# A vision layer with a long convolution and routed experts on one core: columns of the kernel table first, spectrum sums on GpSimd, three low halves moved

## The chip, the cores and the metric

The kernel runs on one core of a Trainium2 chip. The time is the device time of one execution in microseconds; a core's instructions run on TensorE (PE), VectorE (DVE), ScalarE (ACT), GpSimd (POOL) and the queues of SyncE (SP), each in its own program order, held together by semaphores.

## What is computed

```python
h = tok(x)                                  # three patch levels (1, 2, 4), Hilbert order, fused to 192: (8, 256, 192)
h = concatenate([cls_tok, h], axis=1)       # (8, 257, 192)
# attention stand-in: a long convolution along the sequence
dA = softplus(log_delta)[:, None] * (A_real + 1j * A_imag)
K  = einsum('dn,dnl->dl', C * (exp(dA) - 1) / A * B_mat, exp(dA * l)).real
h  = h + irfft(rfft(layernorm(h), n=2L) * rfft(K, n=2L))[:, :L]
# routed feed-forward: 8 experts, the best 2 of each token
p, i = top_k(softmax(layernorm(h) @ w_gate), 2)
h  = h + sum_k p_k * gelu(layernorm(h) @ w_fc[i_k]) @ w_proj[i_k]
```

The batch is 8, the model width 192, the hidden width 768. Everything is float32 at the interface.

## The kernel before, in words

The order of every engine's work is written out by hand; there is no scheduler. Engines meet through counting semaphores: `wait_ge(s, n)` holds an engine until the semaphore has reached n, and everything behind it in that engine's program waits too.

**Tables of K.** The kernel K of the convolution is a product of two tables, `ytab` (offset within 8 steps) and `xtab` (32 multiples of 8 steps, for 192 columns). `xtab` comes in four parts of 8 rows: ScalarE fills each part with envelopes and makes its sines in `xe[k]`, and VectorE multiplies the two (`part_done(k)`, L976, 1536 elements each). TensorE then forms K in 48 groups of 4 columns (L1452), each group reading its 4 columns of all four parts, behind `xtab_ready`. VectorE adds the needed diagonal pieces into `kd` (L1044 to L1048), TensorE regroups it (L1464), and after a transform (L1473) it stands in `khat`.

**Tokens.** The patches of level 0 are gathered by GpSimd in two halves (L598). TensorE transposes each half (`turn_level0`, L1410), fuses it (`fused`, L1424), and ScalarE copies the result into `h` (L756). Statistics of `h` are made by VectorE (`bn_stats`, `bn_aggr`), the power of -1/2 by GpSimd (`root(n)`, L605, in a fixed order of eleven), and the first normalised pair of images by VectorE (`first_norm`, L1008). SyncE loads pieces of the expert weights for a bound of their size (`bound_load`), then the two transform tables `fwd` and `inv`, then the gate weights.

**Spectrum.** The eight images go in four pairs c. For each, TensorE's `transform(c)` (L1487) gives the real and imaginary spectrum in PSUM in two halves f. VectorE's `products(c, f)` makes four products with `khat` (L1135 to L1138: two into `yhat`, two into the buffer `cross`) and two sums (L1140, L1142) that finish the complex product in `yhat`. TensorE's `inverse(c)` (L1533) goes back. `second_stats(c)` on VectorE adds the result to `h` (L1149) and makes the second statistics; GpSimd makes the root; VectorE `mean_times_root` (L1067) releases ScalarE's `second_norm(c)` (L821) and its cast (L832). GpSimd makes the low part of that cast (`x_low`, L616 and L617).

**Logits.** For each pair TensorE transposes the normalised rows (`turn_x`, L1508), ScalarE copies them (`x_turned`, L837), TensorE makes logit strips (L1517), ScalarE copies them (`strips`, L843), TensorE turns them back (`logits_back`, L1524) and VectorE copies them (`pair_logits`, L1164). `beside(n)` (L1356) is n products whose result nobody reads. Behind the last pair VectorE picks the two experts of each token (from L1227), ScalarE makes an Exp (L880), and VectorE computes each row's place; the rows go to HBM (L571) and GpSimd gathers them per block (L629).

**Expert weights.** The weights are cut into 24 units, three per expert (two of `w_fc`, one of `w_proj`). SyncE loads a unit into a room, ScalarE makes its rounded float16 half (`high_parts`, L801), VectorE the remainder (`low_parts`, L1096), which waits for `piece_high` of the same unit and counts `piece_low`. A room is loaded again only when `piece_low` says that its former unit is done. In ScalarE's program the halves 3, 4 and 5 stand here:

```python
            x_turned(0)
            second_norm(1)
            strips(0)
            high_parts(3, 4, 5)
            second_norm(2)
            x_turned(1)
```

In SyncE's program unit 11 (expert 3's third) is loaded behind the routed rows and waits for `piece_low` 6, low half 5; the loads of expert 4 stand behind it.

**Blocks.** Forty blocks of 128 routed rows follow: gather, copy, first product (L1620), Gelu (L886), transposes (L1643), second product (L1630, L1635), scatter with addition.

Of the kernel before, what the change touches and what calls it, by code (L numbers as in the profile page):

```python
# [30 lines left out]
ALU = mybir.AluOpType  # L31
# [4 lines left out]
B, CH, IMG = 8, 3, 64  # L36
D = 192
EMB = 64
GP = 16
# [7 lines left out]
XP = 8  # L47
# [22 lines left out]
READY_UNITS = 11  # L70

# [117 lines left out]
def vit_layer(nc, t, out):  # L189

    with ExitStack() as ctx:
# [306 lines left out]
        def _(sp):  # L498
# [32 lines left out]
            for n in range(8, 2 * BOUND_PIECES):  # L531
                bound_load(n)
            sp.dma_start(fwd[:, :, :], t["fwd"]).then_inc(four_in, 16)
# [52 lines left out]
        def _(pool):  # L586
# [20 lines left out]

            pool.wait_ge(edge_zero, 3)
            for n in range(6):
                root(n)  # L610

# [9 lines left out]
            for k in range(B // 2):  # L621
                root(7 + k)
                x_low(k)
# [275 lines left out]
        def _(dve):  # L899
# [73 lines left out]
            def part_done(k):  # L973
                dve.wait_ge(xenv_ready, k + 1)
                dve.wait_ge(xsin_ready, k + 1)
                v.tensor_tensor(xtab[:, k * XP:(k + 1) * XP], xtab[:, k * XP:(k + 1) * XP], xe[k],  # L976
                                ALU.mult).then_inc(xtab_ready, 1)
# [44 lines left out]
            v.tensor_copy(z_shared[ROW0:P, :], ps[ROW0:P, 6, 0:D]).then_inc(zs_sb, 1)  # L1022
            dve.wait_ge(zs_sb, 1)
# [5 lines left out]
            part_done(0)  # L1029
            part_done(1)  # L1030
            part_done(2)
            part_done(3)

            for b in range(B):
# [7 lines left out]
            dve.wait_ge(kps_ready, 1)  # L1042
            k_all = pf[:, 2048:2048 + D * TB].rearrange("p (g a c) -> p g a c", c=CG, a=TA)
            own.link(v.tensor_scalar(kd, k_all[:, :, :, 0], C["cmask"][:, 0:1], None, ALU.mult))  # L1044
            for c in range(1, CG - 1):
                own.link(v.scalar_tensor_tensor(out=kd, in0=k_all[:, :, :, c], scalar=C["cmask"][:, c:c + 1], in1=kd,
                                                op0=ALU.mult, op1=ALU.add))
            v.scalar_tensor_tensor(out=kd, in0=k_all[:, :, :, CG - 1], scalar=C["cmask"][:, CG - 1:CG], in1=kd,  # L1048
                                   op0=ALU.mult, op1=ALU.add).then_inc(ksb_ready, 1)
# [78 lines left out]
            def products(c, f):  # L1128

                n = 2 * c + f  # L1130
                dve.wait_ge(uhat_ps, n + 1)
                re, im = (ps[:, 2 * f + k, 0:2 * D].rearrange("p (b d) -> p b d", b=2) for k in range(2))
# [6 lines left out]
                own.sync()  # L1139
# [582 lines left out]
```

## Time and profile before

| | |
|---|---|
| median of 3 runs | 335.48 us (333.14 to 336.66) |
| the profiled execution, own time | 335.33 us |
| its span | 333.5 us |
| TensorE, VectorE, ScalarE, GpSimd busy | 85%, 68%, 53%, 52% of the span |
| granted TensorE clock, mean | 0.925 of full |
| block loop | from 157.5 us to the end |

The profile is of one execution. The span runs from its first instruction to its last; the execution's own time is 1.8 us longer. Times in views are microseconds from the span's start. A row of a timeline gives the start, the length, the engine, the line of the kernel, what it writes and reads, and in brackets how long the engine stood idle before it and what released it.

### The profile page before, as it was taken

Reading aid. Unit: us, or ns where it says so; the run is one execution under the profiler, and the core shown is the slowest. Engines: PE = TensorE matmul, PEld = TensorE weight load, DVE = VectorE, ACT = ScalarE, POOL = GpSimd, SP = SyncE. Lnnn points to the kernel's source line nnn. Section 1 sums busy time; section 2 is a strip of 40 time slices with the busy share of each in tenths; the row PEclk is TensorE's granted clock in tenths of the full one; section 3 lists DMA queues with packets and bytes.
Section 4 is the critical chain, followed back from the end, with each engine's and each line's share of the span. In section 5 each row is a group of like instructions: output and inputs, shape, how many; then the busy total and the mean of one; then the engine's idle time right before and its main releaser. Section 6 shows DMA issues by size and latency. Waiting matters only on the chain.

```text
span 333.5 us, 7370 instructions
## 1 busy us (share of the span) xinstructions
PE 282.4 (85%) x2480; PEld 219.0 (66%) x2480; DVE 227.0 (68%) x518; ACT 176.5 (53%) x271; POOL 173.6 (52%) x149
## 2 busy tenths in 40 slices
PE   0295999799999998148798999999999999999950
PEld 0295858695555655147576788888878888877840
DVE  3899998759979956999898944444455544544430
ACT  5899975245243477920688744444444444444420
POOL 4777777202020336205377666666666667666431
PEclk9996569799999999757999999999999999999995
DMA  6878276600055503663995223232332323322200
GB/s 187 278 159 326 70 256 222 242 2 0 3 169 162 143 24 104 183 198 87 326 343 112 31 41 52 42 51 44 52 50 36 43 43 46 53 42 26 23 0 0
DMA packets 22960, 35.59 MB, mean 107 GB/s; under 512 B 5206, under 2 KB 16332, under 8 KB 22926
## 3 DMA queue, kind: packets, MB, share of 16 engines
q1 hardware_dynamic: 13262, 26.77, 25.1%
q0 software_dynamic: 8960, 7.25, 14.1%
q10 hardware_dynamic: 704, 1.10, 1.0%
q8 instruction: 23, 0.38, 0.5%
q14 instruction: 11, 0.09, 0.1%
HBM read 29.52 MB, written 7.16 MB: 110 GB/s over the span
## 4 chain that ended last, share of the span: by engine, by line
PE 72%; ACT 9%; DMA 7%; DVE 6%; issue 3%; SPq 1%; POOL 1%; POOLq 0%; DVEq 0%
PE ps L1620 19%; PE ps L1635 11%; PE ps L1643 7%; PE ps L1533 6%; PE ps L1487 6%; PE ps L1630 6%; ACT wroom L678 2%; ACT wroom L689 2%; PE ps L1612 2%; DMA sroom<-x_rows,idx 2%; DMA sroom<-a_imag 2%; DMA out<-sroom,idx 2%; PE ps L1377 2%; DMA uroom<-w_proj 1%; PE ps L1452 1%
## 5 line engine op out<-in xcount | busy, mean ns | idle before, releaser
L638 POOL DMA_INDIRECT out<-sroom,idx x40 | 64.3, 1607 | 50.9 <-DVE sroom L1319 29.7
L1620 PE MATMUL ps<-wroom,sroom 128*128 x400 | 71.6, 326 | 3.6 <-issue 2.7
L1326 DVE SCALAR_TENSOR_TENSOR sroom<-ps,wsc,sroom 128x768 f16<-128x768 f32 x40 | 40.7, 1016 | 37.5 <-ACT sroom L890 37.5
L890 ACT ACTIVATE sroom<-ps,wsc 128x768 f16<-128x768 f32 x40 | 36.0, 901 | 50.3 <-PE ps L1643 50.3
L629 POOL DMA_INDIRECT sroom<-x_rows,idx x40 | 46.4, 1161 | 29.8 <-DVE idx L1294 17.9
L886 ACT ACTIVATE sroom<-ps,wsc 128x768 f32<-128x768 f32 x40 | 36.1, 902 | 42.4 <-PE ps L1620 42.4
L1620 PEld LDWEIGHTS ps<-wroom,sroom 128*128 128x128 f16 x400 | 38.3, 98 | 26.5 <-issue 5.4
L1635 PE MATMUL ps<-wroom,sroom 128*128 x480 | 46.5, 247 | 0.2 <-DVE sroom L1326 0.2
L605 POOL TENSOR_TENSOR rstd<-veps,mhalf 128x2 f32<-128x2 f32 (+3 forms) x11 | 10.4, 944 | 56.5 <-DVE veps L1016 56.5
L598 POOL DMA_INDIRECT sroom<-px,id_sb x32 | 34.6, 1081 | 9.8 <-issue 9.8
L1635 PEld LDWEIGHTS ps<-wroom,sroom 128*128 128x128 f16 x480 | 37.3, 97 | 3.4 <-issue 0.5
L1319 DVE TENSOR_SCALAR sroom<-ps,gate 128x192 f32<-128x192 f32 x40 | 16.7, 418 | 31.1 <-PE ps L1635 28.2
L1643 PE MATMUL ps<-cst,sroom 128*128 128x128 f32 x240 | 32.7, 273 | 0.0
L1630 PE MATMUL ps<-wroom,sroom 128*128 x240 | 26.6, 246 | 1.1 <-ACT sroom L890 1.1
L1643 PEld LDWEIGHTS ps<-cst,sroom 128*128 128x128 f32 x240 | 26.4, 141 | 0.0
L1533 PE MATMUL ps<-sroom,inv_sb 128*128 128x384 f32 x64 | 21.6, 489 | 0.0
L1487 PE MATMUL ps<-uroom,fwd_sb 128*128 128x384 f32 x64 | 21.4, 488 | 0.0
L1366 PE MATMUL ps<-wroom,sroom 128*48 128x128 f32 x64 | 8.9, 306 | 14.5 <-DVE wroom L951 14.5
L1630 PEld LDWEIGHTS ps<-wroom,sroom 128*128 128x128 f16 x240 | 19.5, 98 | 1.6 <-issue 1.3
L1366 PEld LDWEIGHTS ps<-wroom,sroom 128*48 128x48 f32 x64 | 8.4, 139 | 14.7 <-issue 14.4
L1487 PEld LDWEIGHTS ps<-uroom,fwd_sb 128*128 128x128 f32 x64 | 12.0, 190 | 8.3 <-issue 0.3
L1533 PEld LDWEIGHTS ps<-sroom,inv_sb 128*128 128x128 f32 x64 | 11.8, 190 | 8.1 <-issue 0.7
(275 smaller groups left out, 480.1 us busy)
## 6 DMA issues: line engine op xcount, KB each, us to landing
stage<-w_fc SPq DMA_DIRECT2D x5, 512.0 KB, 4.4
stage<-w_proj SPq DMA_DIRECT2D x5, 512.0 KB, 5.4
stage<-w_proj SPq DMA_DIRECT2D x4, 576.0 KB, 5.4
uroom<-w_fc SPq DMA_DIRECT2D x4, 512.0 KB, 5.9
uroom<-w_proj SPq DMA_DIRECT2D x4, 512.0 KB, 4.9
x_rows<-sroom SPq DMA_DIRECT2D x2, 800.0 KB
sroom<-w_fc SPq DMA_DIRECT2D x4, 384.0 KB, 4.6
sroom<-w_fc SPq DMA_DIRECT2D x8, 192.0 KB, 4.7
```

The costliest lines, as they stand in the source:

```text
L598: nc.gpsimd.indirect_dma_start(raw0[:, half, g * B * 3:(g + 1) * B * 3], None, t["px0"], bass.IndirectOffsetOnAxis(ap=id0[:, half * GP + g ...
L629: nc.gpsimd.indirect_dma_start(xs[:, r, :], None, x_rows, bass.IndirectOffsetOnAxis(ap=idx[:, i:i + 1].bitcast(U32), axis=0), bounds_check ...
L638: nc.gpsimd.indirect_dma_start(out_rows, bass.IndirectOffsetOnAxis(ap=idx[:, i:i + 1].bitcast(U32), axis=0), o_sb[:, i % O_RING, :], None, ...
L886: nc.scalar.activation(hs[:, par].rearrange("p (k n) -> p k n", k=2), ps[:, 0:2, 0:H // 2], ACT.Gelu_apprx_tanh, scale=fc_back).then_inc(h ...
L890: nc.scalar.activation(hh[:, par].rearrange("p (k n) -> p k n", k=2), ps[:, 2:4, 0:H // 2], ACT.Copy, scale=h_scale).then_inc(hh_ready, 1)
L1326: v.scalar_tensor_tensor(out=hl[:, par].rearrange("p (k n) -> p k n", k=2), in0=ps[:, 2:4, 0:H // 2], scalar=h_scale, in1=hh[:, par].rearr ...
L1487: ins = mm(ps[:, 2 * f + k, 0:2 * D], lhsT=fwd[:, m, kt * P:(kt + 1) * P], rhs=u[:, m, 2 * c:2 * c + 2, :], start=m == 0, stop=m == 1)
L1533: ins = mm(ps[:, y_bank(c) + lt, 0:2 * D], lhsT=inv[:, kt, lt * P:(lt + 1) * P], rhs=yhat[:, kt, 2 * c:2 * c + 2, :], start=kt == 0, stop= ...
L1620: ins = mm(ps[:, half, 0:H // 2], lhsT=x3[:, par, x * P:(x + 1) * P], rhs=fc16[:, bass.ds(e * H + (w * N_FC + half * (H // 2)), H // 2)], ...
L1630: mm(ps[:, 5 + par, 0:D], lhsT=hh[:, par, k * P:(k + 1) * P], rhs=pj16[:, bass.ds(e * HT * D + (N_PJ + k * D), D)], start=k == 0, stop=False)
L1635: ins = mm(ps[:, 5 + par, 0:D], lhsT=hidden[:, par, k * P:(k + 1) * P], rhs=pj16[:, bass.ds(e * HT * D + k * D, D)], start=False, stop=k = ...
L1643: ins = nc.tensor.transpose(ps[:, 2 + k // 3, (k % 3) * P:(k % 3 + 1) * P], hs[:, par, k * P:(k + 1) * P], ident)
```

## The change

1. **K by columns.** Each part of `xtab` is multiplied in two slices: the columns of the first 36 groups (144) and the remaining 48. The last columns of parts 0 and 1 are done before the addition L1026, then the first columns of all four, then the last columns of parts 2 and 3. TensorE waits for six slices before its first group and for eight at group 36. VectorE's reduction of K moves ahead of the statistics of the first half.
2. **Tables later.** SyncE waits for the second half of the gathered patches before it loads `fwd` and `inv`.
3. **Sums on GpSimd.** The two sums of each `products(c, f)` become `spectrum(c, f)` on GpSimd, set among its roots; from the second pair on, VectorE waits for the sums of the pair before (they read `cross`).
4. **Low halves.** `low_parts(3, 4)`, so far behind `pair_logits(2)`, and low half 5, so far behind the routing, stand behind `products(3, 1)`, ahead of `second_stats(2)`. ScalarE's program is unchanged.

```diff
+FIRST_GROUPS = 36
...
                 bound_load(n)
+            sp.wait_ge(raw0_in[1], 16 * GP)
             sp.dma_start(fwd[:, :, :], t["fwd"]).then_inc(four_in, 16)
             sp.dma_start(inv[:, :, :], t["inv"]).then_inc(four_in, 16)
...
+            def spectrum(c, f):
+
+                pool.wait_ge(prod_ready, 2 * c + f + 1)
+                yr, yi = (yhat[:, 2 * k + f, 2 * c:2 * c + 2, :] for k in range(2))
+                nc.gpsimd.tensor_tensor(yr, yr, cross[:, f, 0], ALU.subtract).then_inc(yhat_ready, 1)
+                nc.gpsimd.tensor_tensor(yi, yi, cross[:, f, 1], ALU.add).then_inc(yhat_ready, 1)
...
-            def part_done(k):
+            def part_done(k, cols):
                 dve.wait_ge(xenv_ready, k + 1)
                 dve.wait_ge(xsin_ready, k + 1)
-                v.tensor_tensor(xtab[:, k * XP:(k + 1) * XP], xtab[:, k * XP:(k + 1) * XP], xe[k],
-                                ALU.mult).then_inc(xtab_ready, 1)
+                part = xtab[:, k * XP:(k + 1) * XP, cols]
+                v.tensor_tensor(part, part, xe[k][:, :, cols], ALU.mult).then_inc(xtab_ready, 1)
+
+            first_cols, last_cols = slice(0, CG * FIRST_GROUPS), slice(CG * FIRST_GROUPS, D)
...
                 dve.wait_ge(uhat_ps, n + 1)
+                if c:
+                    dve.wait_ge(yhat_ready, 2 * (n - 2) + 2)
...
                 v.tensor_tensor(cross[:, f, 1], im, kr, ALU.mult).then_inc(prod_ready, 1)
-                own.sync()
-                v.tensor_tensor(yr, yr, cross[:, f, 0], ALU.subtract).then_inc(yhat_ready, 1)
-                dve.wait_ge(prod_ready, n + 1)
-                v.tensor_tensor(yi, yi, cross[:, f, 1], ALU.add).then_inc(yhat_ready, 1)
...
             products(3, 1)
+            low_parts(3, 4, 5)
             n2 = second_stats(2)
...
             pair_logits(2)
-            low_parts(3, 4)
...
-            low_parts(5, 6, 7)
+            low_parts(6, 7)
...
             pe.wait_ge(ytab_ready, 1)
-            pe.wait_ge(xtab_ready, 4)
+            pe.wait_ge(xtab_ready, 6)
             pe.wait_ge(zs_sb, 1)
             for g in range(NG):
+                if g == FIRST_GROUPS:
+                    pe.wait_ge(xtab_ready, 8)
```

VectorE between the table of `z` and the first pair's statistics, before (L976 the table multiplies, L1026 the addition for `zt`, L1036 and L1039 the statistics of the first half, L1044 to L1048 the reduction of K):

```order
L1026 TENSOR_TENSOR sroom<-ps,sroom 64x1536
L976 TENSOR_TENSOR wroom<-wroom 128x1536 x4
L1036 BN_STATS stats<-hroom 128x6 x8
L1039 BN_AGGR mv<-stats 128x2 x8
L1016 TENSOR_SCALAR veps<-mv 128x8
L1044 TENSOR_SCALAR wroom<-ps,cst 128x384
L1046 SCALAR_TENSOR_TENSOR wroom<-ps,cst,wroom 128x384 x2
L1048 SCALAR_TENSOR_TENSOR wroom<-ps,cst,wroom 128x384
```

and in the changed kernel (L998, L1051, L1069 and L1072, L1061 to L1065 are the same in its numbering):

```order
L998 TENSOR_TENSOR wroom<-wroom 128x8x48 x2
L1051 TENSOR_TENSOR sroom<-ps,sroom 64x1536
L998 TENSOR_TENSOR wroom<-wroom 128x8x144 x4
L998 TENSOR_TENSOR wroom<-wroom 128x8x48 x2
L1061 TENSOR_SCALAR wroom<-ps,cst 128x384
L1063 SCALAR_TENSOR_TENSOR wroom<-ps,cst,wroom 128x384 x2
L1065 SCALAR_TENSOR_TENSOR wroom<-ps,cst,wroom 128x384
L1069 BN_STATS stats<-hroom 128x6 x8
L1072 BN_AGGR mv<-stats 128x2 x8
L1039 TENSOR_SCALAR veps<-mv 128x8
```

The table multiplies are now eight in three places, and the reduction of K stands ahead of the statistics.

VectorE from the last pair's products to the third pair's second normalisation, before (L1135 to L1142 products and sums, L1149 the addition to `h`, L1164 a logits copy):

```order
L1135 TENSOR_TENSOR sroom<-ps,khat 128x384
L1136 TENSOR_TENSOR wroom<-ps,khat 128x384
L1137 TENSOR_TENSOR sroom<-ps,khat 128x384
L1138 TENSOR_TENSOR wroom<-ps,khat 128x384
L1140 TENSOR_TENSOR sroom<-sroom,wroom 128x384
L1142 TENSOR_TENSOR sroom<-sroom,wroom 128x384
L1149 TENSOR_TENSOR hroom<-hroom,ps 128x384 x2
L1153 BN_STATS stats<-hroom 128x6 x4
L1157 BN_AGGR mv<-stats 128x2 x4
L1016 TENSOR_SCALAR veps<-mv 128x2x2
L1164 COPY lg<-ps 128x2x16
L1067 SCALAR_TENSOR_TENSOR nmr<-mv,rstd 128x2x2
```

and now (L1162 to L1165, L1172, L1187, L1121):

```order
L1162 TENSOR_TENSOR sroom<-ps,khat 128x384
L1163 TENSOR_TENSOR wroom<-ps,khat 128x384
L1164 TENSOR_TENSOR sroom<-ps,khat 128x384
L1165 TENSOR_TENSOR wroom<-ps,khat 128x384
L1121 SCALAR_TENSOR_TENSOR wroom<-sroom,wsc,wroom 128x768 x2
L1121 SCALAR_TENSOR_TENSOR wroom<-stage,wsc,wroom 128x1152
L1172 TENSOR_TENSOR hroom<-hroom,ps 128x384 x2
L1176 BN_STATS stats<-hroom 128x6 x4
L1180 BN_AGGR mv<-stats 128x2 x4
L1039 TENSOR_SCALAR veps<-mv 128x2x2
L1187 COPY lg<-ps 128x2x16
L1092 SCALAR_TENSOR_TENSOR nmr<-mv,rstd 128x2x2
```

The two sums are gone, and three low halves stand between the last products and the third pair's addition.

GpSimd's arithmetic around the third and fourth pair, before (L605 roots, L616 and L617 the low parts of x):

```order
L605 TENSOR_TENSOR rstd<-veps,mhalf 128x2x2 x2
L616 TENSOR_TENSOR sroom<-sroom 128x2x2x64
L617 TENSOR_TENSOR sroom<-sroom 128x2x2x128
L605 TENSOR_TENSOR rstd<-veps,mhalf 128x2x2
L616 TENSOR_TENSOR sroom<-sroom 128x2x2x64
L617 TENSOR_TENSOR sroom<-sroom 128x2x2x128
```

and now (L607 roots, L614 and L615 the sums, L631 and L632 the low parts of x):

```order
L614 TENSOR_TENSOR sroom<-sroom,wroom 128x384
L615 TENSOR_TENSOR sroom<-sroom,wroom 128x384
L607 TENSOR_TENSOR rstd<-veps,mhalf 128x2x2
L614 TENSOR_TENSOR sroom<-sroom,wroom 128x384
L615 TENSOR_TENSOR sroom<-sroom,wroom 128x384
L614 TENSOR_TENSOR sroom<-sroom,wroom 128x384
L615 TENSOR_TENSOR sroom<-sroom,wroom 128x384
L631 TENSOR_TENSOR sroom<-sroom 128x2x2x64
L632 TENSOR_TENSOR sroom<-sroom 128x2x2x128
L607 TENSOR_TENSOR rstd<-veps,mhalf 128x2x2
L631 TENSOR_TENSOR sroom<-sroom 128x2x2x64
L632 TENSOR_TENSOR sroom<-sroom 128x2x2x128
```

The sums stand among the roots, and the first low part of x behind the last pair's sums.

## Rows read from the trace of the kernel before

**Rows 1.** TensorE's timeline: start us, us, engine, line, operation, count, idle before and releaser.

```profile
36.06 1.94 PE L1394 MATMUL ps<-cst,hroom 128*96 128x128 f32 x8
...
61.48 4.49 PE L1452 MATMUL ps<-wroom 128*32 128x128 f32 x96 [1.85 <-issue]
...
75.08 5.32 PE L1487 MATMUL ps<-uroom,fwd_sb 128*128 128x384 f32 x16
...
124.15 1.51 PE L1544 MATMUL ps<-sroom,cst 128*32 128x192 f32 x32
...
128.41 0.42 PE L1517 MATMUL ps<-sroom,wga 128*32 128x128 f32 x8 [0.63 <-ACT sroom L838]
...
129.12 1.18 PE L1356 MATMUL ps<-ltri,ones 128*128 128x128 bf16 x18
...
133.97 0.33 PE L1524 MATMUL ps<-cst,sroom 128*128 128x128 f32 x1
```

**Rows 2.** VectorE's timeline, same columns.

```profile
52.83 1.76 DVE L1026 TENSOR_TENSOR sroom<-ps,sroom 64x1536 f32<-64x1536 f32 x1 [1.04 <-ACT sroom L717]
...
54.62 6.76 DVE L976 TENSOR_TENSOR wroom<-wroom 128x1536 f32<-128x1536 f32 x4
...
66.04 0.62 DVE L1044 TENSOR_SCALAR wroom<-ps,cst 128x384 f32<-128x384 f32 x1 [1.68 <-PE ps L1452]
...
73.17 1.25 DVE L1008 TENSOR_SCALAR uroom<-hroom,mv,rstd 128x192 f32<-128x192 f32 x4 [0.82 <-POOL rstd L605]
...
111.37 1.49 DVE L1140 TENSOR_TENSOR sroom<-sroom,wroom 128x384 f32<-128x384 f32 x1
...
117.21 0.56 DVE L1149 TENSOR_TENSOR hroom<-hroom,ps 128x384 f32<-128x384 f32 x1 [0.55 <-PE ps L1533]
...
132.22 2.79 DVE L1096 SCALAR_TENSOR_TENSOR wroom<-sroom,wsc,wroom 128x768 f16<-128x768 f32 x2
...
136.43 0.30 DVE L1227 TENSOR_REDUCE rs<-lg 128x17 f32<-128x136 f32 x1
```

**Rows 3.** Stretches, all engines: busy us and instructions of each, TensorE's clock, DMA share, GB/s.

```profile
58.30:61.90 3.60, 1.05 (x24) 0.91 (x28) 3.60 (x5) 1.49 (x1) 0.56 (x1) 1.00 1.03 402
...
61.90:65.40 3.50, 3.50 (x78) 3.50 (x72) 2.39 (x16) 0.60 (x1) 0.89 (x1) 0.51 0.47 165
...
156.00:162.00 6.00, 3.14 (x22) 1.83 (x22) 5.34 (x11) 2.17 (x3) 4.74 (x4) 1.00 0.96 296
```

**Rows 4.** GpSimd's timeline.

```profile
64.51 1.68 POOL L605 TENSOR_TENSOR rstd<-veps,mhalf 128x8 f32<-128x8 f32 x1 [5.65 <-DVE veps L1016]
...
111.28 1.16 POOL L617 TENSOR_TENSOR sroom<-sroom 128x512 f16<-128x512 f32 x1
```

**Rows 5.** ScalarE's timeline.

```profile
118.12 1.75 ACT L801 ACTIVATE wroom<-sroom,wsc 128x768 f16<-128x768 f32 x2
...
121.33 1.86 ACT L821 ACTIVATE sroom<-hroom,nmr,rstd 128x192 f32<-128x192 f32 x4 [0.32 <-DVE nmr L1067]
...
124.26 0.60 ACT L837 ACTIVATE sroom<-ps 128x512 f32<-128x512 f32 x1 [0.19 <-PE ps L1509]
...
127.29 0.60 ACT L837 ACTIVATE sroom<-ps 128x512 f32<-128x512 f32 x1 [0.49 <-PE ps L1509]
...
128.62 1.86 ACT L821 ACTIVATE sroom<-hroom,nmr,rstd 128x192 f32<-128x192 f32 x4 [0.26 <-DVE nmr L1067]
...
140.30 0.22 ACT L880 ACTIVATE rs<-rs 128x17 f32<-128x17 f32 x1 [0.40 <-DVE rs L1237]
...
159.31 0.90 ACT L886 ACTIVATE sroom<-ps,wsc 128x768 f32<-128x768 f32 x1 [15.83 <-PE ps L1620]
```

**Rows 6.** Chain of waits in order of time, 153 to 163 us.

```profile
154.59 6.20 DMA sroom<-x_rows,idx
...
161.17 0.66 PE ps L1643 x6
```

**Rows 7.** The page's part 6, DMA issues: KB or count, median us to landing.

```profile
sroom<-x_rows,idx POOLq DMA_INDIRECT x40, 2.7
```

More of the change, by code:

```diff
@@ L606, in root @@
                                         ALU.pow).then_inc(rstd_ready, 1)
+            def spectrum(c, f):
[3 more added lines that the diff above has]
+                nc.gpsimd.tensor_tensor(yi, yi, cross[:, f, 1], ALU.add).then_inc(yhat_ready, 1)
             pool.wait_ge(edge_zero, 3)
-            for n in range(6):
+            for n in range(4):
                 root(n)
+            spectrum(0, 0)
+            root(4)
+            spectrum(0, 1)
+            spectrum(1, 0)
+            spectrum(1, 1)
+            root(5)
             def x_low(k):
@@ L620, in _ @@
             root(6)
-            for k in range(B // 2):
+            spectrum(2, 0)
+            spectrum(2, 1)
+            root(7)
+            spectrum(3, 0)
+            spectrum(3, 1)
+            x_low(0)
+            for k in range(1, B // 2):
                 root(7 + k)
@@ L1022, in _ @@
             v.tensor_copy(z_shared[ROW0:P, :], ps[ROW0:P, 6, 0:D]).then_inc(zs_sb, 1)
+            part_done(0, last_cols)
+            part_done(1, last_cols)
             dve.wait_ge(zs_sb, 1)
@@ L1028, in _ @@
                             bc(bc(z_shared[ROW0:P, :], 1, 2), 1, 4), ALU.add).then_inc(z_sb, 1)
[L1029 to L1032, printed above, removed]
+            for k in range(4):
+                part_done(k, first_cols)
+            part_done(2, last_cols)
+            part_done(3, last_cols)
+            dve.wait_ge(kps_ready, 1)
+            k_all = pf[:, 2048:2048 + D * TB].rearrange("p (g a c) -> p g a c", c=CG, a=TA)
+            own.link(v.tensor_scalar(kd, k_all[:, :, :, 0], C["cmask"][:, 0:1], None, ALU.mult))
+            for c in range(1, CG - 1):
+                own.link(v.scalar_tensor_tensor(out=kd, in0=k_all[:, :, :, c], scalar=C["cmask"][:, c:c + 1], in1=kd,
+                                                op0=ALU.mult, op1=ALU.add))
+            v.scalar_tensor_tensor(out=kd, in0=k_all[:, :, :, CG - 1], scalar=C["cmask"][:, CG - 1:CG], in1=kd,
+                                   op0=ALU.mult, op1=ALU.add).then_inc(ksb_ready, 1)
             for b in range(B):
@@ L1041, in _ @@
             half_root = root("half")
[L1042 to L1049, printed above, removed]
             def first_stats(c):
```

## The prediction

> **What bounds the kernel now.** I read the chain of waits first, then the timelines of TensorE, VectorE, ScalarE and GpSimd between 50 and 163 us, then the clock in stretches, and last the landing of the gathers. The change touches only what lies before the block loop, so the question is when the loop's second block starts. Three stages differ in what ends their waits. (1) From 59 to 75 us TensorE idles 1.85 us before the products of K (L1452) [rows 1]; the page calls that wait "issue", but the group starts 0.1 us after VectorE's last table multiply ends at 61.38 [rows 2]. These products run mostly at a granted clock of 0.51 [rows 3], and VectorE, GpSimd and VectorE then make the first normalisation that releases the transforms at 75.08 [rows 1, 2]. (2) From 75 to 123 us TensorE never idles; VectorE is as busy but is not waited for. (3) From 123 us TensorE, ScalarE and VectorE hand each other small pieces; TensorE gives the last logits at 133.97 [rows 1], but VectorE makes two low halves at 132.22 and begins the routing only at 136.43 [rows 2].
>
> **K by columns.** The four multiplies take 6.76 us [rows 2], 1.69 each for 1536 elements. Two slices of 48 columns (384 elements, about 0.47 each) go into the 1.04 us that VectorE now waits before L1026 [rows 2]; the four of 144 columns take about 1.27 each, so the first 36 groups are released at 59.8 and TensorE starts at 59.9, 1.6 earlier [rows 1, 2]. The two last slices (0.9) end at 60.7, long before group 36 needs them. The 0.2 us more that VectorE spends is hidden.
> The clock is worth as much. Before the fall TensorE was busy 1.05 of 3.60 us; in another stretch it was busy 3.14 of 6.00 and kept the full clock [rows 3]. With the gap reduced to some 0.25 us I expect no fall, and the 4.49 us [rows 1] of products to lose half of the 3.4 us or so at the low level: 1.8. The bounds are 0 and 1.9. So K would be 3.4 early, at 62.6.
> Next comes the second half's patch transposition, which needs the last gather of level 0; it waited among other loads while the DMA engines moved 402 GB/s [rows 3], and its copy was made only beside the products of K. The two tables (1 MB, 2.6 us at that rate) now stay behind it, so it should land near 61, under 2.5 us after its issue. The tables themselves, issued then, need under 8 us and are wanted at 72. The wait also holds back the two small gate loads behind them on SyncE's queue; the next work there was due at 90 us. If the gather were late, up to 1 us of this gain is gone.
> VectorE's reduction of K (four instructions like the one at 66.04 [rows 2], to 68.6) now stands ahead of the statistics of the first half (61.38 to 64.5, when GpSimd's root begins [rows 4]: 3.05 with the hand-over taken off). It is 3.4 early too: 62.6 to 65.2, statistics to 68.15, the next pair's to 69.2. But GpSimd's root of eight columns (1.68 us [rows 4]) starts only at 68.2, the next root ends at 70.6, and the normalisation (1.25) at 71.9. TensorE, ready at 71.7, starts the transforms at 72.0: **-3.05 us**, of which the moved statistics took back 0.4. Without the clock's part it is -1.1.
>
> **Sums on GpSimd.** Sixteen additions of 384 elements leave VectorE, some 7.5 us in all (an addition of that size takes 0.56 us, L1149 [rows 2], less the overlap with its neighbour). But TensorE does not wait for VectorE here, and I credit nothing. On GpSimd the nearest row is 512 elements in 1.16 us [rows 4]; by size 0.9 each, 1.8 a pair; the bounds are 0.5 and 1.2. The last pair's sums would end about 111.8 and TensorE wants them at 114.8; that is the nearest call, and at 1.2 each it still holds. New waits on VectorE (the buffer of crossed products) are met a step earlier.
> The price could be on VectorE. L1140, with two operands in SBUF, took 1.49 us, against the 0.56 of L1149, while GpSimd ran its L617 [rows 2, 4], and ended 0.4 us after it. The Trainium skill ("SBUF - State Buffer", SBUF: two separate sides) says so: the pair of ports that the two engines share is an exclusive lock for a whole instruction, and it stops a VectorE instruction with two SBUF inputs. By that rule the remaining products, which read PSUM and one SBUF operand, run free, and the row of L1140 agrees. Only the tiny L1067 and the low halves meet the lock, and there the slack of stage 2 covers it.
>
> **Three low halves behind the last products.** This is what decides. Low half n waits for high half n, and ScalarE makes halves 3, 4 and 5 only after its copy of the first logit strips, from 118.12 to 121.01 [rows 5]; that copy hangs on TensorE and nothing of it is moved. Shifted by -3.05 they end at 116.0, 116.9 and 118.0. VectorE, free at 109.9, stands until 116.05, makes low halves until 119.4 (the third begins at 118.0 and takes 1.4), and only then adds the third pair's result. Queued behind are the two sums, their statistics, the root and the third normalisation. The second sum ended at 117.77 [rows 2]; now it ends at 119.4 + 1.0 = 120.4. The normalisation began 3.56 us after it (121.33 [rows 5]), so now at 123.95. From there every step waits for the one before. It and its cast take 2.7, so ScalarE's copies of the turned x begin at 126.7 instead of 124.26; 3.03 later the next copies (127.29 less 124.26), 129.7; 1.07 later the fourth normalisation, 130.7 against 128.62 [rows 5]. The last logits come at 136.1, +2.1 against before; relative to the shift that is **+5.15**.
> The two low halves at 132.22 are gone: VectorE's routing starts 0.6 after the last logits begin instead of 2.45, **-1.9**, at 136.65.
> ScalarE's iota, high halves and table load follow its last strips and had 0.40 us to spare before the Exp [rows 5]. They are 2.1 late, so Exp ends 1.7 late and VectorE resumes 1.55 late: **+1.3**. So far +1.5.
>
> **The clock in the new gap.** TensorE finishes the last positions at 125.7 - 3.05 = 122.8 [rows 1] and has nothing until the copies end at 127.8: idle 5 us. After the 2.5 us of idling in the 3.6 before 61.9 it was at 0.51 [rows 3], so I expect 1.2 GHz from about 127 on. Transposes: 8 in 1.94 us at the low level [rows 1], one in 0.22, against six in 0.66 [rows 6], one in 0.11; two groups of eight are on the path: +1.75. Eighteen warming products took 1.18 [rows 1]; if they double like the transposes, less their constant end: +0.9. Two groups of logit strips, 0.35 per eight [rows 1], have no row at the low level; between 0.15 and 0.7 each group of sixteen, I take 0.4: +0.8. Together **+3.4**; from 1 (the clock comes back early) to 4.5 (it stays low to the last strips).
>
> **The gathers.** The second gather was 6.20 us under way [rows 6] against a median of 2.7 [rows 7], because SyncE, held by low half 5 behind the routing, then issued the loads of several units at once (the DMA engines were busy 0.96 of 156 to 162 us [rows 3]). With low half 5 done early, the loads of units 11 to 14 go out behind the routed rows, in an idle stretch, 1.9 MB or 5 us. Then the transposes of the hidden rows (161.17 [rows 6]), which stand behind that gather on TensorE, wait only for the Gelu, which ended at 160.2 [rows 5]; and VectorE, without low half 5, makes the first block's copy some 0.4 sooner, so 159.9: **-1.3**. The bounds are 0 and -1.3.
>
> **The sum.** -3.05 + 5.15 - 1.9 + 1.3 + 3.4 - 1.3 = +3.6. The profiled execution took 335.33 us (span 333.5), 0.15 below the median of the runs shown, so the forecast is 339.0, 1% above that median, with an own range of 336.5 to 341.
>
> **Rivals.**
> (a) The clock does not fall in the new gap, or comes back soon after work resumes. For: at 3.14 of 6.00 us busy it held. Against: five idle microseconds are more than the gap that made it fall at 62. Then +0.2 to +1.5: 336.0.
> (b) The late stage has slack that I do not see, so that VectorE's halves are free and only the removed ones count: -3.05 - 1.9 - 1.3 and no clock fall, up to the Exp's limit: about 330.5, faster. For: TensorE alone carried stage 2, and one normalisation is only one of four. Against: ScalarE waited 0.32 us for that normalisation and then 0.19 for TensorE [rows 5], so there was next to no slack.
> (c) K stays at the low level, or the gather is late. The place is 60 to 72 us, the price 2 us, decided by whether the clock is below 1.0 there: 341.0. For: it fell exactly there. Against: the gap is a seventh of what it was.
> (d) The port lock is wider than the rows show and also stops the statistics or small scalars of VectorE, 16 additions of 0.9 us against 7.5 us saved: up to +7 us on an engine with about 4 of slack in that stage: 342. The Trainium skill's page above, which names only instructions with two SBUF inputs or in a two-port mode, leaves this improbable.
> (e) The early unit loads collide with the routed rows' store and delay the first gather; this adds at most 1.5 in the main case.
>
> **How the numbers follow.** Main case 0.50, (a) 0.20, (b) 0.13, (c) 0.10, (d) and (e) 0.07. A measurement of this kernel tells about 1% (3.4 us) from no change, and the main case straddles that edge: of it I count a little over half as slower by over 1%. With (c), (d) and (e), slower is 0.45; the rest of the main case and (a) give 0.42 within 1%; (b) gives 0.13 faster. The range takes in (a), (c) and part of (b): 332.5 to 341.5.
>
> **What would show it.** Right: K's products start at 59.9 at clock 1.0 and the first transform at 72; sums on GpSimd of 0.9 us, products of VectorE unchanged; VectorE idle for 6 us before L1121 (the low halves) with ScalarE's copy as releaser; third normalisation at 124; a TensorE gap of 5 us with the clock at 0.5 behind it; routing at about 140, and a second gather under 4 us. Wrong: no idle of VectorE there, full clock between 127 and 138, or a first transform after 73.5.

## The result and the profile after

The changed kernel takes 340.61 us (median of 6 runs, 338.2 to 342.1) against 335.22 for the kernel before on the same chip: ratio 1.0158, 95% interval 1.0128 to 1.0188, so it is slower by 4.3 to 6.3 us, or 1.6%. The profiled execution has a span of 339.2 us against 333.5, 5.7 more. These are the rows that answer to those of before.

TensorE's timeline of the changed kernel in the K stage: start, length, engine, line, what it writes and reads, count, idle before.

```profile
54.86 4.41 PE L1447 MATMUL ps<-sroom 128*128 128x192 f32 x16 [2.18 <-issue]
...
60.22 2.83 PE L1477 MATMUL ps<-wroom 128*32 128x128 f32 x96
...
72.56 5.40 PE L1512 MATMUL ps<-uroom,fwd_sb 128*128 128x384 f32 x16 [0.25 <-issue]
```

K's products start 1.26 us earlier than before and take 2.83 us in place of 4.49 [rows 1]; the first transform starts 2.52 earlier. TensorE does not idle ahead of L1477: it is itself a little late, because L1447 took 4.41 us (how little, and at which clock, the run with K alone shows below).

VectorE's timeline of the changed kernel, from the last pair's products to the third normalisation's input:

```profile
110.13 0.55 DVE L1165 TENSOR_TENSOR wroom<-ps,khat 128x384 f32<-128x384 f32 x1
116.63 1.95 DVE L1121 SCALAR_TENSOR_TENSOR wroom<-sroom,wsc,wroom 128x768 f16<-128x768 f32 x2 [5.96 <-ACT wroom L822]
118.60 1.42 DVE L1121 SCALAR_TENSOR_TENSOR wroom<-stage,wsc,wroom 128x1152 f16<-128x1152 f32 x1
119.94 1.01 DVE L1172 TENSOR_TENSOR hroom<-hroom,ps 128x384 f32<-128x384 f32 x2
...
123.87 0.62 DVE L1092 SCALAR_TENSOR_TENSOR nmr<-mv,rstd 128x4 f32<-128x4 f32 x1 [1.04 <-POOL rstd L607]
```

The first row's operation is the last of the products; then VectorE stands idle for 5.96 us. What released it was ScalarE's high half. ScalarE's timeline shows the other side:

```profile
109.60 0.60 ACT L858 ACTIVATE sroom<-ps 128x512 f32<-128x512 f32 x1 [6.12 <-PE ps L1534]
...
115.50 0.28 ACT L864 ACTIVATE sroom<-ps 128x128 f32<-128x128 f32 x1 [2.21 <-PE ps L1542]
115.67 1.75 ACT L822 ACTIVATE wroom<-sroom,wsc 128x768 f16<-128x768 f32 x2
117.32 1.24 ACT L822 ACTIVATE wroom<-stage,wsc 128x1152 f16<-128x1152 f32 x1
124.53 1.86 ACT L842 ACTIVATE sroom<-hroom,nmr,rstd 128x192 f32<-128x192 f32 x4 [5.96 <-DVE nmr L1092]
```

The high halves (L822) stand behind the strip's copy at 115.50. The third normalisation (L842) starts at 124.53, 3.20 us after that of before [rows 5], although the first transform was 2.5 us early. Twice in this piece ScalarE waits 6 us: the first wait, ahead of 109.60, is where the high halves could have been made.

TensorE's timeline over the gap, with the last logits as the last row:

```profile
122.08 1.51 PE L1569 MATMUL ps<-sroom,cst 128*32 128x192 f32 x32
128.28 0.66 PE L1542 MATMUL ps<-sroom,wga 128*32 128x128 f32 x8 [4.69 <-ACT sroom L859]
...
133.75 2.10 PE L1379 MATMUL ps<-ltri,ones 128*128 128x128 bf16 x18
...
139.89 0.33 PE L1549 MATMUL ps<-cst,sroom 128*128 128x128 f32 x1
```

The stretches of the changed kernel beside them (busy us and instructions of PE, PEld, DVE, ACT, POOL, then the granted clock, DMA share, GB/s):

```profile
124.00:128.00 4.00, 0.00 (x0) 0.00 (x0) 3.11 (x12) 3.44 (x7) 2.29 (x3) 0.95 0.00 0
128.00:132.00 4.00, 3.72 (x27) 2.14 (x27) 0.26 (x2) 1.27 (x5) 2.05 (x3) 0.50 0.00 0
132.00:136.00 4.00, 3.79 (x38) 2.62 (x37) 2.06 (x7) 3.28 (x8) 1.32 (x3) 0.50 0.35 110
136.00:140.00 4.00, 3.81 (x42) 2.62 (x40) 1.27 (x5) 1.87 (x7) 1.69 (x3) 0.77 0.98 281
...
156.00:160.00 4.00, 4.00 (x44) 4.00 (x42) 3.68 (x13) 0.00 (x0) 1.12 (x2) 0.50 1.04 305
```

TensorE was idle for 4.69 us, its clock was at 0.50 of full behind that (the lower of its two levels, 1.2 in place of 2.4 GHz), and the same 18 products took 2.10 us in place of 1.18 [rows 1]. The last logits are 5.92 us later than before.

From there to the block loop, on VectorE, GpSimd and TensorE (three timelines of the changed kernel):

```profile
140.49 0.30 DVE L1250 TENSOR_REDUCE rs<-lg 128x17 f32<-128x136 f32 x1
...
146.10 0.17 DVE L1265 TENSOR_SCALAR rs<-rs 128x17 f32<-128x17 f32 x1 [1.24 <-ACT rs L901]
...
157.56 0.20 DVE L1317 TENSOR_TENSOR idx<-ps,idx_f 128x40 int32<-128x40 f32 x1
...
167.14 0.34 DVE L1327 COPY sroom<-ps 128x384 f16<-128x384 f16 x1
```

```profile
158.57 1.10 POOL L650 DMA_INDIRECT sroom<-x_rows,idx  x1 [18.79 <-DVE idx L1317]
```

```profile
162.99 0.34 PE L1637 MATMUL ps<-ident,sroom 128*128 128x128 f16 x3 [0.89 <-DMA sroom<-x_rows,idx]
163.87 1.80 PE L1645 MATMUL ps<-wroom,sroom 128*128 x10 [0.54 <-DVE sroom L1327]
...
168.29 1.80 PE L1645 MATMUL ps<-wroom,sroom 128*128 x10 [0.75 <-DVE sroom L1327]
```

The routing (the first row) starts 0.60 us behind the last logits, where it took 2.46 before [rows 1, 2]: the two low halves that no longer stand there are worth 1.86. VectorE waits 1.24 us for the Exp. The indices are written at 157.56 against 152.18, +5.38. The first gather needs 4.4 us from its issue to TensorE's use of it. The second block's products start at 168.29 against 162.48, +5.81, of which the end of the span keeps 5.7.

The sums on GpSimd are two of 1.00 us for each half of a pair, 0.96 apart, and the products that VectorE keeps take 0.55 as before.

### The profile page after: what moved, and what is told of

It is laid out like the page before. It is cut to its first block, busy times and chain, and to the rows that moved or that the text cites. A ratio compares the mean times of both kernels' runs of the same rounds, so it can differ in the third digit from the quotient of the medians.

```text
span 339.2 us, 7384 instructions
## 1 busy us (share of the span) xinstructions
PE 284.8 (84%) x2480; PEld 220.8 (65%) x2480; DVE 220.4 (65%) x506; ACT 175.7 (52%) x271; POOL 186.9 (55%) x165
## 4 chain that ended last, share of the span: by engine, by line
PE 70%; ACT 12%; DMA 6%; DVE 5%; issue 3%; SPq 1%; POOL 1%; POOLq 0%; DVEq 0%
PE ps L1645 20%; PE ps L1660 12%; PE ps L1668 8%; PE ps L1512 6%; PE ps L1655 6%; PE ps L1558 5%; ACT wroom L699 2%; ACT wroom L710 2%; PE ps L1447 2%; DMA stage<-w_proj 2%; PE ps L1637 2%; DMA sroom<-a_imag 2%; DMA sroom<-x_rows,idx 1%; PE ps L1542 1%; ACT wroom L822 1%
## 5 line engine op out<-in xcount | busy, mean ns | idle before, releaser
L650 POOL DMA_INDIRECT sroom<-x_rows,idx x40 | 45.1, 1127 | 30.7 <-DVE idx L1317 18.8
L607 POOL TENSOR_TENSOR rstd<-veps,mhalf 128x2 f32<-128x2 f32 (+3 forms) x11 | 10.4, 951 | 33.1 <-DVE veps L1039 33.1
```

The costliest lines, as they stand in the source:

```text
L650: nc.gpsimd.indirect_dma_start(xs[:, r, :], None, x_rows, bass.IndirectOffsetOnAxis(ap=idx[:, i:i + 1].bitcast(U32), axis=0), bounds_check ...
```

## The experiments

Theory: the three low halves make VectorE wait for ScalarE's high halves, and TensorE's clock falls in the gap that follows; this costs 8.4 us, the K stage gains 2.5, the sums nothing. Against it stand the port lock of VectorE and GpSimd, the early loads of the units, and the Exp. Each kernel was timed in 6 to 12 executions. The difference to the kernel before is the ratio's, with its 95% interval, times 335.2; the columns "third", "idx", "up 0" and "up 1" are the starts of the third normalisation, of the write of the indices and of the first and second block's up products in the one profiled execution. From "up 1" to the end of the span it is 170.9 to 171.8 us in all but two of them.

| kernel | difference, us | third | idx | up 0 | up 1 | span |
|---|---|---|---|---|---|---|
| before | | 121.33 | 152.18 | 157.47 | 162.48 | 333.5 |
| after | +5.3 (4.3 to 6.3) | 124.53 | 157.56 | 163.87 | 168.29 | 339.2 |
| e1 low halves back | -1.2 (-2.1 to -0.3) | 119.25 | 150.06 | 155.36 | 160.25 | 331.6 |
| e2 low halves alone | +7.0 (5.2 to 8.9) | 126.22 | 159.15 | 165.43 | 169.80 | 340.8 |
| e3 K alone | -0.9 (-1.7 to -0.1) | 118.56 | 149.40 | 154.69 | 159.73 | 331.5 |
| e4 sums alone | +0.4 (-0.4 to 1.2) | 120.91 | 151.72 | 157.01 | 162.60 | 333.6 |
| e5 clock held | +5.6 (4.3 to 7.0) | 124.46 | 154.01 | 160.89 | 166.80 | 337.7 |
| e6 high first | -2.0 (-2.9 to -1.1) | 120.41 | 149.98 | 156.29 | 160.66 | 331.7 |
| e7 loads held | +4.4 (2.7 to 6.0) | 124.82 | 155.71 | 160.99 | 165.48 | 336.7 |
| e8 high first, Exp | -2.7 (-3.6 to -1.8) | 119.48 | 147.91 | 154.58 | 160.40 | 331.3 |
| e9 as e8, held | -2.7 (-3.6 to -1.8) | 119.66 | 148.06 | 153.44 | 158.20 | 329.8 |
| e10 as e9, split | +0.5 (-0.5 to 1.4) | 119.30 | 151.60 | 156.99 | 161.61 | 335.0 |
| e11 as e10, fills | +0.5 (-0.5 to 1.6) | 119.33 | 150.73 | 156.00 | 160.68 | 333.3 |
| e12 clock and hold | +2.6 (1.6 to 3.6) | 124.37 | 153.93 | 159.24 | 163.89 | 335.4 |

**The parts apart.** e1 undoes one part in the changed kernel; e2 to e4 do one part each in the kernel before, by the lines of the change itself.

```diff
 e1, in the changed kernel:
             products(3, 1)
-            low_parts(3, 4, 5)
...
             pair_logits(2)
+            low_parts(3, 4)
...
-            low_parts(6, 7)
+            low_parts(5, 6, 7)
```

> The changed kernel with low halves 3, 4 and 5 back at their old places (3 and 4 behind the last pair's logits, 5 ahead of 6 and 7); K by columns, later tables and sums on GpSimd stay. Theory (the three low halves cost about 8.4 us by the wait for ScalarE's high halves and the lower clock behind it, and K gains 2.5): the second normalisation is followed by the third without a gap of VectorE, third normalisation near 118.8, last logits near 131.5, the granted clock stays at 1.00 from 120 to 135, and the time is about 332.7 us, 2.5 below the kernel before. Rival (GpSimd's sums hold VectorE up, or the early loads of the units delay the first gather by themselves): the time stays at 336 or more although the gap is gone.

> The kernel before with low halves 3, 4 and 5 moved behind products(3, 1) and nothing else. Theory: VectorE waits some 4 to 6 us for ScalarE's high halves, the clock falls behind the gap, the Exp comes 1.3 us later: 342 to 344 us, more than the whole change costs. Rival (the loss needs the sums on GpSimd as well, by VectorE's port lock, or K's earlier end): about 338 or less.

> The kernel before with K by columns and the tables loaded later, nothing else. Theory: K's products start at 60.2 in place of 61.48 and run at full clock, first transform near 72.6 in place of 75.08, and the gain reaches the end: 332.5 to 333 us. Rival (the gain is given back because the units' loads are issued earlier and meet the first gather, or the gather waits for something that did not move): 334.5 to 335.5 us, with the last logits 2.5 earlier and the first up product less than 1 us earlier.

> The kernel before with the sums of the complex products on GpSimd, nothing else. Theory: no part of the chain, within 0.6 us of the kernel before (335.2). Rival (gain): VectorE is freed of 16 operations of 0.5 us, 3 to 4 us less if the stage of the pairs is bound by VectorE. Rival (loss): the inverse transform waits for GpSimd's slower sums or VectorE for the port, 337 or more.

The low halves alone cost 7.0 us, and the rest together gains 1.2: moved back, they turn the change from a loss into a small gain. ScalarE's timeline of e2 has the same wait without any sum on GpSimd and without K's earlier end, so neither the lock nor K has a part in it:

```profile
119.03 1.24 ACT L801 ACTIVATE wroom<-stage,wsc 128x1152 f16<-128x1152 f32 x1
126.22 0.99 ACT L821 ACTIVATE sroom<-hroom,nmr,rstd 128x192 f32<-128x192 f32 x2 [5.95 <-DVE nmr L1067]
```

The sums alone change nothing. K alone gains 0.1 to 1.7 us, less than I expected; its profile shows 2.0 less span and 2.75 less at "up 1". Its TensorE timeline, and as the last row VectorE's slices in the changed kernel, tell what bounds the start:

```profile
54.70 2.84 PE L1430 MATMUL ps<-sroom 128*128 128x192 f32 x16 [2.67 <-issue]
57.37 1.08 PE L1383 MATMUL ps<-uroom 128*128 128x128 bf16 x16
59.89 2.83 PE L1460 MATMUL ps<-wroom 128*32 128x128 f32 x96 [1.44 <-issue]
```

```profile
54.79 6.10 DVE L998 TENSOR_TENSOR wroom<-wroom 128x1152 f32<-128x1152 f32 x6
```

L1430 is the changed kernel's L1447. At full clock it takes 2.84 us, TensorE is ready early, waits 1.44 and starts K's products at 59.89, when VectorE's first columns are done: 5.27 us after VectorE began its six slices (at 54.62 in e3). In the changed kernel's profile it takes 4.41, largely at the low clock, and TensorE comes at 60.22, 5.43 us after VectorE began. So TensorE's own lateness is 0.16 us of the 0.33 between the two starts; the other 0.17 is that VectorE's slices began later. L1447 takes over 4 us in three of the eleven profiles with K by columns. By the chains of waits, the fourth transform starts at 105.97, 105.23 and 105.53 in the three profiles with K as before, and between 103.16 and 104.07 in the eleven with K by columns; the means are 105.58 and 103.48, so the gain is 2.1 us rather than 2.5. Why the timed runs show only half of it stays open.

**The clock in the gap.**

```diff
 e5, TensorE, in the changed kernel:
             last_positions()
+            for _ in range(70):
+                mm(ps[:, 3, 2 * D:2 * D + P], lhsT=ones16[:, :], rhs=ltri16[:, :], start=True, stop=True)
             logit_strips(1)
```

> The changed kernel with 70 more products of TensorE (128x128, bf16, into columns that nothing reads) behind the last positions' products, 0.066 us each at full clock by the 18 of the kernel before, which fill the gap of 4.7 us; VectorE's wait for the high halves stays. Theory (of the 8.4 us of the block, 3.4 are the lower clock of TensorE behind the gap): the granted clock stays at 1.00 from 127 to 138, the fourth normalisation starts at 131.5 or earlier in place of 132.4, the last logits at 136.5 in place of 139.9, the time is 3.4 us less, 337.2 us. Rival (the wait alone costs it all, because ScalarE and VectorE set the pace between the short products): 340 us and more, with the clock at 1.00 all the same.

TensorE's timeline of e5 around the gap and at the block loop:

```profile
123.45 4.08 PE L1594 MATMUL ps<-ltri,ones 128*128 128x128 bf16 x70
128.21 0.43 PE L1542 MATMUL ps<-sroom,wga 128*32 128x128 f32 x8 [0.68 <-ACT sroom L859]
...
131.88 1.18 PE L1379 MATMUL ps<-ltri,ones 128*128 128x128 bf16 x18
...
136.35 0.33 PE L1549 MATMUL ps<-cst,sroom 128*128 128x128 f32 x1
...
160.89 3.33 PE L1647 MATMUL ps<-wroom,sroom 128*128 x10 [0.54 <-DVE sroom L1327]
```

The same stretches of e5:

```profile
136.00:140.00 4.00, 0.54 (x5) 0.23 (x3) 3.10 (x12) 3.98 (x5) 0.24 (x1) 1.00 1.02 289
140.00:144.00 4.00, 1.34 (x18) 1.26 (x18) 2.53 (x11) 3.97 (x5) 0.00 (x0) 0.52 0.20 44
...
160.00:164.00 4.00, 3.45 (x13) 1.67 (x14) 3.58 (x6) 0.00 (x0) 1.10 (x2) 0.58 0.77 179
```

The clock stayed at 1.00 to 140, and the last logits came at 136.35, 3.54 us earlier: the price of the clock up to there was sized right. Yet the time did not move by more than the intervals allow (+5.6 against +5.3). The fall to 0.52 from 140 to 144 took nothing back, since the changed kernel is low there too: the indices still come 3.55 us earlier. The loss is behind them. TensorE waited 1.94 us for the first gather, where it waited 0.89 in the changed kernel, and the clock was at 0.58 from 160 to 164, where the first block's products took 3.33 us in place of 1.80. So 2.0 of the 3.5 us were gone by "up 1" in this profile. The six timed executions show none of the rest; where it went, one profile does not tell.

**The order on ScalarE, and the Exp.**

```diff
 e6, ScalarE, in the changed kernel (e8: both):
             second_norm(0)
+            high_parts(3, 4, 5)
             x_turned(0)
...
             strips(0)
-            high_parts(3, 4, 5)
 e8 in addition:
-            high_parts(*range(6, 9))
+            high_parts(6, 7)
...
-            high_parts(9, 10)
+            high_parts(8, 9, 10)
```

> The changed kernel with ScalarE's high halves 3, 4 and 5 ahead of the first pair's turned copy, where ScalarE waits 6.1 us for TensorE (103.5 to 109.6), in place of behind the first strip; VectorE's order is that of the changed kernel. Theory (the low halves cost because they wait for high halves that ScalarE makes late, not by their own time on VectorE): VectorE goes from products(3, 1) at 111 through 3.3 us of low halves without a wait, the gap of TensorE is gone and its clock stays at 1.00, last logits near 131, the Exp still waits for ScalarE (+1.3 us): 332.5 to 333.5 us. Rival (VectorE's own 3.3 us in front of the second statistics cost it): third normalisation at 120 or later, last logits 134 or later, 336 us and more.

> As the run with the high halves first, and high half 8 moved behind the Exp. Theory (the Exp waits for ScalarE's queue of 1.9 us for the iota copy, 2.9 us of high halves and a table load of 1.3 us): the Exp starts 1.2 us earlier and the reader of it on VectorE has no wait, 1.2 us less than the run without it: 331.3 to 332.3 us. Rival (the time is bound behind it by the gather and the low halves): the same time as the run without it.

With VectorE's order untouched, the earlier high halves take away 7.3 us. This is the cause shown from the other side: it was the wait, not the place of the low halves. But their place is not free. The timelines of e6, VectorE and then GpSimd:

```profile
111.13 2.68 DVE L1121 SCALAR_TENSOR_TENSOR wroom<-sroom,wsc,wroom 128x768 f16<-128x768 f32 x2
113.74 2.15 DVE L1121 SCALAR_TENSOR_TENSOR wroom<-stage,wsc,wroom 128x1152 f16<-128x1152 f32 x1
```

```profile
111.29 1.70 POOL L614 TENSOR_TENSOR sroom<-sroom,wroom 128x384 f32<-128x384 f32 x1 [0.62 <-DVE wroom L1165]
112.97 1.70 POOL L615 TENSOR_TENSOR sroom<-sroom,wroom 128x384 f32<-128x384 f32 x1
```

Without the wait the low halves run beside the last pair's sums, and each side holds up the other: 2.68 us for two in place of 1.95, 2.15 for 1.42, and on GpSimd 1.70 for 1.00 each. The Exp's move in e8 took VectorE's wait of 1.23 us away, and in the profiles the indices came 2.07 us earlier (0.9 of it from the K stage). The time followed by 0.7, within the intervals; in e8's profile the first block's products ran at the low clock (3.21 us).

**The early loads.**

```diff
 e7, SyncE, in the changed kernel (e9: the same in e8):
+            sp.wait_ge(piece_low, 7)
             unit_loads_of(3, (2,))
```

> The changed kernel with SyncE holding the last piece of expert 3 and expert 4's pieces until low half 6 is made, so that they are issued behind the first gather as in the kernel before. Theory (the early loads lengthen the first gather from 3.0 to 4.4 us): the gather takes about 3.0 us, the first up product starts 1.4 us earlier, at 162.5, the second at 167 or later since its copy waits behind the low halves: 339.2 to 340 us, 0.6 to 1.4 less. Rival (the gather's length has another cause, or the second copy's wait sets the pace alone): first gather still 4.4 us, or no change of the time, 340.6 us.

> As the run with the high halves first and the Exp earlier, and SyncE holding the last piece of expert 3 and expert 4's pieces until low half 6 is made. Theory (the early loads cost 1 us at the first up product, and 1.5 us more where TensorE then idles long enough that this product runs at the low clock): idx to the first up product 5.3 us in place of 6.7, to the second 9.8 in place of 12.5, first up product 1.8 us long, 2 to 2.7 us less than the run without the hold: 330 to 331 us. Rival (the length of the gather does not reach the end, since VectorE's low halves set the second product): no more than 0.5 us less, 332.3 us or more.

From idx to "up 0" it is 5.29 us before, 5.27 to 5.39 in every kernel whose loads of experts 3 and 4 are issued behind the first gather (e1, e3, e4, e7, e9 to e12), and 6.28 to 6.88 in those where they go ahead of it (after, e2, e5, e6, e8). The rows of e7, GpSimd and then TensorE:

```profile
156.72 1.10 POOL L651 DMA_INDIRECT sroom<-x_rows,idx  x1 [18.77 <-DVE idx L1318]
```

```profile
160.11 0.34 PE L1638 MATMUL ps<-ident,sroom 128*128 128x128 f16 x3 [0.17 <-issue]
160.99 1.80 PE L1646 MATMUL ps<-wroom,sroom 128*128 x10 [0.54 <-DVE sroom L1328]
```

The gather is there before TensorE asks for it. The timed gain is 0.9 us at the changed kernel with intervals that overlap. From e8 to e9 the profile shows what the theory said (first up product 1.80 us in place of 3.21, "up 1" 2.2 earlier, the span 1.5 less), but the ratios are equal, as the rival said; whether e8's low clock at that place is the rule over its runs I cannot tell from one profile. The profile of e7 has another 2 us that the hold does not make. Its TensorE timeline has these rows where the changed kernel has 2.10 us for the same 18 products:

```profile
129.15 0.65 PE L1543 MATMUL ps<-sroom,wgb 64*32 64x128 f32 x8
...
133.22 0.42 PE L1543 MATMUL ps<-sroom,wgb 64*32 64x128 f32 x8
133.58 1.18 PE L1380 MATMUL ps<-ltri,ones 128*128 128x128 bf16 x18
```

The clock was back by 133, with the same work ahead of it. So one profile of such a stage is uncertain by 2 us.

> The changed kernel with both the 70 more products in TensorE's gap and SyncE's hold of the loads. Theory (the 3.4 us that the kept clock saves at the last logits were given back at the first up product, which ran 3.33 us at low clock behind the long gather): with the gather at 3.0 us the first up product runs 1.8 us, the second starts at 164 or earlier, and 3 us of the saving reach the end: 335.5 to 336.5 us. Rival (the saving is lost elsewhere): 338 us or more.

With both, the time is 2.7 us less than the changed kernel's, and 1.8 less than e7's. The indices come at 153.93 as in e5, but "up 0" runs at full clock. One alone gave -0.9, the other +0.3, both together -2.7 (each within 1 to 2 us). The profiles put one loss of the saving in the fall behind the long gather. The timed runs agree, but hardly prove it: with the loads held, the fill is worth 1.8 us, and the intervals of e7 and e12 overlap. The time is still 1.1 above the 336.5 that I expected at most, so it is not the only place.

**Low halves in the gaps, and more products.**

```diff
 e10, VectorE, in e9 (e11 in addition, TensorE: beside(55) behind
 logits_back(3), beside(40) behind the ranks' products):
             products(3, 1)
-            low_parts(3, 4, 5)
             n2 = second_stats(2)
+            low_parts(3)
             pair_logits(0)
             mean_times_root(2, n2, norm_ready)
+            low_parts(4)
             n3 = second_stats(3)
+            low_parts(5)
             pair_logits(1)
```

> As the run before it, with the low halves in VectorE's three waits for TensorE: 3 ahead of the first pair's logits, 4 ahead of the fourth statistics, 5 ahead of the second pair's logits (waits of 1.25, 1.61 and 1.67 us where the low halves are back at their old places). Theory (in one block of 3.3 us they hold up the second statistics by 1.2 us even without a wait, in the gaps they cost nothing): third normalisation 1.2 us earlier against K's end, last logits 0.4 to 1.2 us earlier, 0.4 to 1.2 us less than the run before it. Rival (the block hid behind TensorE's queue all along): the same within 0.3 us.

> As the run with the split low halves, with 55 more products of TensorE behind the last pair's logits and 40 behind the ranks' products, in its waits of 4.7 and 3.6 us for VectorE (into columns that nothing reads). Theory (the clock falls there because TensorE idles, and the products of the slots, 2.84 us at low clock on the chain, then run at full clock): granted clock 1.00 from 128 to 150, slots' products 1.5 us, first gather 1.3 us earlier and the time 1.3 us less. Rival (as in the run with the clock held behind the gap, the fall only comes later and meets work that ran at full clock before): the time stays the same.

e10 was expected to gain and lost 3.2 us against e9. (Its profiled execution is longer than most of its twelve, 336.8 us against a median of 335.1, so the 5.2 us that its span is behind e9's are too many; at the indices it is 3.5 behind.) The timelines of e10, GpSimd and then VectorE:

```profile
116.88 1.72 POOL L608 TENSOR_TENSOR rstd<-veps,mhalf 128x4 f32<-128x4 f32 x1 [2.74 <-DVE veps L1040]
...
123.97 2.11 POOL L608 TENSOR_TENSOR rstd<-veps,mhalf 128x4 f32<-128x4 f32 x1 [3.61 <-DVE veps L1040]
...
130.42 1.14 POOL L633 TENSOR_TENSOR sroom<-sroom 128x512 f16<-128x512 f32 x1
```

```profile
116.71 1.01 DVE L1122 SCALAR_TENSOR_TENSOR wroom<-sroom,wsc,wroom 128x768 f16<-128x768 f32 x1
...
119.18 1.99 DVE L1122 SCALAR_TENSOR_TENSOR wroom<-sroom,wsc,wroom 128x768 f16<-128x768 f32 x1
...
129.84 1.83 DVE L1032 TENSOR_SCALAR sroom<-h_last,mv,rstd 8x192 f32<-8x192 f32 x1 [0.66 <-POOL rstd L608]
```

VectorE's waits for TensorE were also the places in which GpSimd makes its root of 1.02 us. With a low half beside it the root takes 1.72 and 2.11, and the low half beside GpSimd's low parts of x 1.99 in place of 1.01. The fourth root is then so late that GpSimd's next low parts fall on the last positions' normalisation, which takes 1.83 us in place of 0.37 in e9. The Trainium skill says why in "SBUF - State Buffer", section SBUF: two separate sides: the pair of ports is given to whichever instruction starts first, for its whole length, and the other blocks fully. The rows agree: L1032 ends at 131.67, 0.11 us behind L633. L1032 reads one tensor from SBUF, with two scalars per row, so what can be held up is more than the two-operand instructions that the prediction counted. TensorE meanwhile waits, and its clock is at 0.50 from 132 to 136, when it makes the last logits; e9 makes them between 128 and 132, at 1.00.

e11's expectation failed too. By the time its 55 products came the clock had already fallen (5.81 us for them); it was back at 1.00 from 140 to 144 and had fallen again when the slots' products ran, at 2.83 us as in e10. The fillers raised the clock for a while (the indices come 0.87 us earlier than in e10, in one profile each), but not where the slots' products run, and the time is the same.

## Why the prediction was right in its sum, and which step of it failed

The forecast was 339.0 us, with an own range of 336.5 to 341; it was 340.6, inside the range near its upper end. The number by itself would fit rival (c), 341.0, better; it is the rows that decide for the main case. Two of its steps were off, K in size and the gathers in sign.

- **K, -3.05.** Measured -2.52 in the profile of the changed kernel, about 2 over all profiles. The products ran at full clock and gained 1.66 of the 1.8 expected. The start of 59.9 was right in e3 (59.89) and 0.3 early for the changed kernel's profile: half of that is VectorE's own start, half the products of L1447 ahead of K's, which the prediction did not look at and which the low clock makes 1.6 us longer.
- **The sums, 0.** Right, e4; 1.00 us each against 0.9. That the lock of VectorE and GpSimd costs nothing in the change as it stands is luck: the 6 us wait keeps the low halves and the sums apart. The prediction had named the low halves as meeting it; with the wait gone (e6) the lock lengthens the three by 1.46 us.
- **The low halves, +5.15 and the clock, +3.4.** Together 8.55 against 8.44 measured at the last logits (5.92 later, and the 2.52 of K that was taken back). The wait was 5.96 us against "6 us", the third normalisation at 124.53 against 123.95. The clock's part is shown by e5 as 3.54. But a saving there does not reach the end, since the clock falls elsewhere for it: as a term of this sum it held, as a price that could be won back it did not.
- **The removed low halves, -1.9, and the Exp, +1.3.** Measured -1.86 and +1.32 (the indices are 5.38 late, the routing 4.06 [rows 2]).
- **The gathers, -1.3.** This step failed: it came out at +0.4 (idx to "up 1" 10.73 us against 10.30). I saw the second gather get free and put the loads "in an idle stretch" of 5 us. They were still under way when the first gather was issued (DMA share 1.04 from 156 to 160 in the changed kernel), so rival (e) took the place of that gain; and once the second gather had landed early, the second block's copy, at 167.14, stood behind the three low halves that VectorE makes between the two copies (163.91 to 167.2), which before had ended ahead of the second gather. e7 shows the first half of this.

The step on the gathers explains 1.7 of the 2.1 us by which the span missed the sum, K the rest. Of the rivals, (a) fell by the clock rows, though in e7's profile the clock was back by 132; (b) fell by the wait, (c) by K's products at full clock (2.83 us) and (d) by e4, for the order of the change. That a small operation of VectorE can be held up, as (d) says, e10 shows at another place.

e9 is the best of the kernels, 332.16 us against 335.0 for the kernel before on its chip, ratio 0.992 (0.9892 to 0.9947), and is faster than both; e8 has the same ratio.

## What to carry to other kernels

Before work is moved on one engine, look at what it reads and when the other engine makes that: here the same low halves cost 7 us or nothing, by the place of three high halves in ScalarE's program. An idle stretch on VectorE is free only if GpSimd does not work in it, and a transfer released early is free only if nothing that is waited for is issued while it lasts. A term that is a clock level can be counted in a sum, but that does not make it a saving: with the gap filled, the clock was low at a later place where the chain passes, and the time stayed.

## What the runs showed of the hardware

- VectorE's low halves (two operands in SBUF) and GpSimd's additions lengthened each other: 1.42 to 2.15 us, and 1.00 to 1.70 (e6). Even an operation of 8x192 elements went from 0.37 to 1.83 us beside two instructions of GpSimd (e10, against e9).
- The granted clock was back at 1.00 by 132 in e7 and not before 137 in the changed kernel, with the same instructions before it: the low stretch behind a gap is not of a fixed length.
- Holding the clock by 70 more products had no effect on the time that the runs can tell from nothing (+0.3 us, within 2). Together with the hold of the loads it gave 2.7 us, and the hold alone 0.9 (e5, e12, e7).
